# Product keys: tokens loaded ahead of the output table; last pair's output product turned round in two halves

## The edit

Five things are done. The table `up` is asked for after the second pair's tokens. VectorE splits the first pair before it normalises the second. ScalarE runs one square root at the end of the first attention and after the last hidden values of the product keys, so that the table of that function is in place at the next stage's head. The last pair's output product has table chunks stationary and tokens moving, 128 of the 256 tokens at a time (the first 64 of each tile, then the last 64): 64 products for the first half, in batches of 11 between the scatters of steps 4 to 7 and 31 behind the last, and 64 for the second half after the last `weigh`. Its result has features on partitions, so ScalarE copies it to SBUF and TensorE turns it back with 4 transposes before the residual is added.

```diff
@@ -95,7 +95,10 @@
             act.wait_ge(a_ready, k + 1)
             act.activation(root[:], a[:], ACT.Sqrt).then_inc(root_ready, 1)
 
-    return on_vector, on_scalar
+    def table(act):
+        act.activation(root[:], a[:], ACT.Sqrt)
+
+    return on_vector, on_scalar, table
 
 
 def attention(nc, tag, x_in, x_out, mv, ctxT, wqT, wkT, wvT, woT, bmask, ident_d, rope=None, mask=None,
@@ -197,7 +200,7 @@
         av_ready, sum_inv, o_ready, out_ready, res_done, stats = (sem(n) for n in (
             "av_ready", "sum_inv", "o_ready", "out_ready", "res_done", "stats"))
 
-        scale_dve, scale_act = row_scale(nc, ctx, mv, scale, False, tag + "_ln")
+        scale_dve, scale_act, sqrt_table = row_scale(nc, ctx, mv, scale, False, tag + "_ln")
         NCONST = 4 + (4 if rope else 1) + (1 if mask is not None else 0) + (2 if route else 0)
         NXA = 16 * (2 if mask is not None else 1)
 
@@ -539,6 +542,8 @@
             steps(act, step)
             if route:
                 route.exps(act, LAST_BATCH)
+            else:
+                sqrt_table(act)
 
         @block.vector
         def _(dve):
@@ -981,7 +986,9 @@
         h_ready, hid_ready, one_hot, eq_ready, w_ready, weighted = (sem(n) for n in (
             "h_ready", "hid_ready", "one_hot", "eq_ready", "w_ready", "weighted"))
         out_ready, summed, stats = sem("out_ready"), sem("summed"), sem("stats")
-        scale_dve, scale_act = row_scale(nc, ctx, mv, scale, True, "pe_ln")
+        flat_ready, flat_copied = sem("flat_ready"), sem("flat_copied")
+        flat, last_out = xT[:, 0], ps_t
+        scale_dve, scale_act, sqrt_table = row_scale(nc, ctx, mv, scale, True, "pe_ln")
         STEPS = 13
         block = ctx.enter_context(nc.Block())
 
@@ -993,7 +1000,6 @@
             sp.dma_start(x[:], pair_of(x_in, 0)).then_inc(x_loaded, 16)
             for dst, src in ((ident, ident_d), (identh, identh_d), (iota8, iota8_d), (iota, iota_d)):
                 sp.dma_start(dst[:], src).then_inc(consts, 16)
-            sp.dma_start(up[:], up_d).then_inc(up_loaded, 16)
 
             def load(m):
                 sp.wait_ge(y_ready, m)
@@ -1007,6 +1013,7 @@
                 sp.dma_start(pair_of(x_out, m), xo[:]).then_inc(stored, 16)
 
             load(1)
+            sp.dma_start(up[:], up_d).then_inc(up_loaded, 16)
             load(2)
             residual(0)
             for m in range(PAIRS - 3):
@@ -1126,9 +1133,38 @@
                 for p in range(2):
                     step(mm * 2 + p, p)
             step(PAIRS - 2, 0, turns=False)
-            for k in range(NG):
+            EARLY_K = NG // 2
+            edge = EARLY_K * TG
+            spots = [(c, f) for c in range(DC) for f in range(NF)]
+
+            def turned_outputs(c, f, tokens):
+                cols_of = slice(0, edge) if tokens == 0 else slice(edge, P)
+                return pe.matmul(ps_s[:, c, 0:T2].rearrange("p (q t) -> p q t", q=2)[:, :, cols_of],
+                                 up[:, f, c * P:(c + 1) * P],
+                                 hid[:, 1, f, :].rearrange("p (q t) -> p q t", q=2)[:, :, cols_of],
+                                 start=(f == 0), stop=(f == NF - 1))
+
+            for k in range(EARLY_K + 1):
                 weights(PAIRS - 1, k)
-            outputs(PAIRS - 1, 1)
+            pe.wait_ge(sim_ready, 2 * PAIRS)
+            pe.wait_ge(weighted, (PAIRS - 1) * NB + 2 * EARLY_K)
+            for k in range(EARLY_K + 1, NG):
+                for c, f in spots[(k - EARLY_K - 1) * 11:(k - EARLY_K) * 11]:
+                    turned_outputs(c, f, 0)
+                weights(PAIRS - 1, k)
+            for c, f in spots[(NG - EARLY_K - 1) * 11:]:
+                turned_outputs(c, f, 0)
+            pe.wait_ge(weighted, PAIRS * NB)
+            for c in range(DC):
+                for f in range(NF):
+                    last = turned_outputs(c, f, 1)
+                last.then_inc(flat_ready, 1)
+            pe.wait_ge(selT_copied, PAIRS)
+            for c in range(DC):
+                pe.wait_ge(flat_copied, c + 1)
+                for q in range(2):
+                    last = pe.transpose(last_out[:, q, c * P:(c + 1) * P], flat[:, c, q * P:(q + 1) * P], ident[:])
+            last.then_inc(out_ready, 1)
 
         @block.scalar
         def _(act):
@@ -1185,6 +1221,11 @@
                 for p in range(2):
                     step(mm * 2 + p, p)
             step(PAIRS - 2, 0, turns=False)
+            sqrt_table(act)
+            act.wait_ge(x_split, PAIRS)
+            for c in range(DC):
+                act.wait_ge(flat_ready, c + 1)
+                act.activation(flat[:, c], ps_s[:, c, 0:T2], ACT.Copy).then_inc(flat_copied, 1)
 
         @block.vector
         def _(dve):
@@ -1300,14 +1341,14 @@
                     v = hid[:, p, :, q * P + k * TG:q * P + (k + 1) * TG]
                     dve.tensor_tensor(v, v, ps_w[:, q], ALU.mult).then_inc(weighted, 1)
 
-            def finish(m, p):
+            def finish(m, p, src=ps_o):
 
                 dve.wait_ge(out_ready, m + 1)
                 dve.wait_ge(xr_loaded, m * 16 + 16)
                 if not (isinstance(m, int) and m == 0):
                     dve.wait_ge(stored, m * 16)
                 for q in range(2):
-                    dve.scalar_tensor_tensor(xo[:, q, :], ps_o[:, q, :], w_unit[:, p, q:q + 1], xr[:, q, :],
+                    dve.scalar_tensor_tensor(xo[:, q, :], src[:, q, :], w_unit[:, p, q:q + 1], xr[:, q, :],
                                              ALU.mult, ALU.add).then_inc(summed, 1)
                 dve.wait_ge(summed, m * 2 + 2)
                 dve.bn_stats(st[:, 0, :], xo[:, 0, :])
@@ -1341,8 +1382,8 @@
                 dve.scalar_tensor_tensor(x_lo[:, p], xT[:, p], YS, x_hi[:, p], ALU.mult, ALU.subtract).then_inc(x_split, 1)
 
             norm(0)
+            split(0, 0)
             norm(1)
-            split(0, 0)
             winners(0, 0)
             split(1, 1)
             step(0, 0, before=False)
@@ -1352,7 +1393,7 @@
                     step(mm * 2 + p, p)
             step(PAIRS - 2, 0, turns=False)
             step(PAIRS - 1, 1, turns=False, follows=False)
-            finish(PAIRS - 1, 1)
+            finish(PAIRS - 1, 1, last_out)
 
 
 ROW = D + 4
```

## The program it belongs to

```python
x = x + _L0_xattn_ref(_layernorm(x), ctx, ctx, ...)
x = x + _L0_ffn_ref(_layernorm(x), w_q, keys, expert_down, expert_up, norm_w)
x = x + _L1_xattn_ref(_layernorm(x), ctx, ctx, mask, ...)
x = x + _L1_ffn_ref(_layernorm(x), ...)

# _L0_ffn_ref: 8 heads, 64 x 64 = 4096 experts, the best 8 of each head
fs, pk = jax.lax.top_k(all_sc, K)
fi = jnp.take_along_axis(all_idx, pk, axis=-1)
hidden = jax.nn.gelu(jnp.einsum('btd,bthkd->bthk', xn, expert_down[fi]), approximate=False)
hidden = hidden * jax.nn.relu(fs)
return jnp.einsum('bthk,bthkd->btd', hidden, expert_up[fi])
```

## Where the time went without the edit

| | before |
|---|---|
| median of 3 runs | 1774.57 us |
| profiled execution, its own time | 1773.8 us |
| span of its profile | 1772.1 us |
| PE busy | 1630.9 us (92%) |
| DVE busy | 1324.0 us (75%) |
| ACT busy | 674.8 us (38%) |
| product-key stage | about 289 to 1366 us of the span |
| transfer of `up`, 4096 KB, issue to landing | 13.9 us |

### Profiler output for the unedited kernel

One profiled execution on the slowest core, in us unless ns is written; L12 is line 12 of the kernel. 1 busy time (PEld: TensorE's weight loads), 2 busy tenths in 40 slices (PEclk: granted clock), 3 DMA queues, 4 the chain that ended last, 5 costly groups with the idle time before them and its releaser, 6 DMA issues. The chain is left out here.

```text
span 1772.1 us, 46118 instructions
## 1 busy us (share of the span) xinstructions
PE 1630.9 (92%) x18004; PEld 1372.5 (77%) x18004; DVE 1324.0 (75%) x5007; ACT 674.8 (38%) x1826; POOL 132.9 (7%) x181
## 2 busy tenths in 40 slices
PE   2999995899999999999999999999977799999577
PEld 1899993688888888888888888788866688888445
DVE  5566773888888888888888788788892677787544
ACT  1877993422123113213212212312201577766322
POOL 2000000000000000000000000000000211114334
PEclk7999997999999999999999999999988799999779
DMA  8211113000111011011010000000001213223131
GB/s 267 83 47 57 57 52 140 7 2 17 16 32 26 9 32 32 3 31 32 3 32 27 10 18 26 27 2 13 15 2 50 38 56 102 91 80 94 60 118 59
DMA packets 67383, 82.68 MB, mean 47 GB/s; under 512 B 16316, under 2 KB 59014, under 8 KB 66647
## 3 DMA queue, kind: packets, MB, share of 16 engines
q1 hardware_dynamic: 55286, 58.53, 11.7%
q0 software_dynamic: 7712, 16.88, 3.2%
q10 hardware_dynamic: 4160, 4.19, 0.7%
HBM read 59.32 MB, written 25.30 MB: 48 GB/s over the span
## 5 line engine op out<-in xcount | busy, mean ns | idle before, releaser
L1086 PE MATMUL pe_ps_o<-pe_up,pb_hid 128*128 128x256 f32 x2048 | 449.9, 381 | 1.4 <-DVE pb_hid L1301 1.4
L1086 PEld LDWEIGHTS pe_ps_o<-pe_up,pb_hid 128*128 128x128 f32 x2048 | 388.0, 191 | 53.5 <-DVE pb_hid L1301 1.6
L1063 PE MATMUL pe_ps_h<-pe_x_hi,pb_halves 128*128 128x256 f16 x2048 | 357.5, 274 | 1.1 <-ACT pb_hid L1156 1.1
L1156 ACT ACTIVATE pb_hid<-pe_ps_h,pb_back 128x512 f32<-128x512 f32 x256 | 175.9, 687 | 417.2 <-PE pe_ps_h L1063 417.1
L1063 PE MATMUL pe_ps_h<-pe_x_lo,pb_halves 128*128 128x256 f16 x1024 | 279.6, 273 | 0.0
L501 ACT ACTIVATE a_pr<-a_ps_s,a_mx 128x77 f32<-128x77 f32 x1024 | 240.4, 361 | 22.2 <-DVE a_mx L575 20.7
L1301 DVE TENSOR_TENSOR pb_hid<-pb_hid,pe_ps_w 128x512 f32<-128x512 f32 x256 | 164.5, 684 | 100.0 <-PE pe_ps_w L1076 99.5
L1063 PEld LDWEIGHTS pe_ps_h<-pe_x_hi,pb_halves 128*128 128x128 f16 x2048 | 200.5, 98 | 29.7 <-ACT pb_hid L1156 1.4
L399 PE MATMUL a_ps_v<-a_vals_bd,a_pT 128*128 128x136 f32 x1280 | 190.0, 279 | 0.5 <-ACT a_pT L492 0.5
L575 DVE TENSOR_REDUCE a_mx<-a_ps_s 128x4 f32<-128x308 f32 x256 | 121.8, 476 | 91.8 <-PE a_ps_s L373 91.6
L1076 PEld LDWEIGHTS pe_ps_w<-pe_cols,pe_rows 64*128 64x128 f16 x8192 | 131.8, 97 | 69.3 <-issue 69.3
(11 more groups left out here) (240 smaller groups left out, 2147.9 us busy)
## 6 DMA issues: line engine op xcount, KB each, us to landing
slots_d<-in_blank SPq DMA_DIRECT2D x8, 520.0 KB, 10.2
pb_halves<-in_x ACTq DMA_DIRECT2D x4, 1024.0 KB, 14.8
a_xa<-in_x POOLq DMA_DIRECT2D x32, 128.0 KB, 2.3
a_xr<-in_x SPq DMA_DIRECT2D x32, 128.0 KB, 2.1
pb_hid<-in_down SPq DMA_DIRECT2D x1, 4096.0 KB, 18.4
x<-a_xo SPq DMA_DIRECT2D x32, 128.0 KB, 1.7
pe_x<-x SPq DMA_DIRECT2D x16, 256.0 KB, 10.3
pe_up<-in_up SPq DMA_DIRECT2D x1, 4096.0 KB, 13.9
```

Of the source, the lines that this page charges most:

```text
L1063: last = pe.matmul(ps_h[:, g % 2, j, :], w_part[:, c, f, :], x_part[:, p, c, :], start=(c == 0 and n == 0), stop=(c == DC - 1 and n == 2))
L1086: last = pe.matmul(ps_o[:, q, :], hid[:, p, f, q * P:(q + 1) * P], up[:, f, :], start=(f == 0), stop=(f == NF - 1))
L1156: act.activation(hid[:, p, 2 * g:2 * g + 2, :], ps_h[:, g % 2], ACT.Gelu, scale=back[:, 0:1]).then_inc(hid_ready, 1)
```

## Timing with the edit

Run time went down by 0.96%.

The changed kernel takes 1757.58 us (median of 4 runs, 1756.97 to 1758.18) against 1774.49 us for the kernel before in the same measurement: 0.9904 of it, 95% interval 0.9888 to 0.9919. That is 16.9 us, where 18.2 us were forecast. The profiled span went from 1772.1 to 1755.3 us, 16.8 us less.

The account below looks back on a forecast made before the run. PE is busy 92% of the span, but the change acts at the product-key stage's head and tail, where it isn't. Head 10.6, tail 7.3 and second attention 0.3 sum to 18.2 us, so 1756.4 us; range 1751 to 1763 us.

Parts of the forecast that it names:

- Head: Start of the product-key stage: first split no longer waits for the second pair's tokens, 9.3 us, plus square-root table; 10.6 us gained.
- Square-root table: Table loaded before it is needed: 1.3 us off the product-key head, 0.3 us at the second attention's head.
- the 9.3 us of the wait: Product-key head: first pair's split can start near 297.6 instead of 306.9 us, after ScalarE's copy; 9.3 us gained.
- Tail: End of the product-key stage: 66 turned instructions go between scatters, so the stage's end moves from 1363.1 to 1355.8; 7.3 us gained.
- the time of one instruction of 128 columns: Turned output product in the tail: 0.109 us per instruction, from 0.116 us for 136 columns; 14.0 us a half.
- The other side: Tail: PE's clock stays low through the turned product, tail some 13 us longer, 1777 us; held unlikely, slower given 0.01.

## Looking back

### Why the prediction was right, and what was off by a little

**The main cause.** The change made the kernel 16.9 us faster because two stretches in which TensorE or VectorE stood waiting shrank, at either end of the product-key stage. The head, from the stage's first VectorE instruction to the first scatter (the small products that spread a pair's expert weights), shrank by 10.2 us (54.37 to 44.14 us). The tail, from the last pair's first scatter to its residual, shrank by 7.0 us (55.80 to 48.83 us). The 15 pairs between them took 963.77 and 963.64 us. With both orders of the head put back the kernel took 1766.6 us and its head 54.38 us; with the tail put back it took 1763.2 us and its tail 56.93 us. The forecast, 18.2 us from the same two places, had the right mechanism in both and was 1.3 us too high: 0.4 us in the head, 0.3 us in the tail, 0.3 us at the second attention, and the rest outside the change.

**Head, forecast 10.6 us, measured 10.2 us.** The step was that a wait of 10.99 us for the second pair's tokens, queued behind a 4 MB transfer, stood ahead of the first pair's split (into the two fp16 parts that the first similarities need) in VectorE's order of work. It held: the first similarities started 8.12 us after the stage's start instead of 18.35 us. With the early square roots left out, so that only the two reorderings act, the split started 8.41 us after the stage's start instead of 17.61: 9.2 us, where 9.3 were forecast. What the forecast did not say is that either of the two reorderings nearly suffices. With the table asked for first again, the head lost 2.4 us; with VectorE normalising first again, 1.1 us; with both, 10.2 us. The split was behind a chain of two links, and cutting either one freed it from the long wait. What the second cut adds is small: without the late table the winners' search begins 2.8 us later, and without the early split the split waits for a short transfer, of 2.9 us in that trace and 4.1 us in the changed kernel's.

The Trainium skill ("DMA: Bandwidth & Descriptors", Queues, rings and completion order) says that on each DMA engine the descriptors of one issuing queue are consumed in ring order. The traces agree: behind the table the tokens reached VectorE at 306.1 us, whenever they were asked for (293.95 to 295.17 us); asked for ahead of it, they were there at most 4.4 us after the request.

**Square-root table, forecast 1.3 us in the head and 0.3 us at the second attention.** The load is 1.28 us long, but the wait that it stood in shrank by 1.04 us (5.23 to 4.19 us from the first layernorm instruction to the first normalised pair), and by nothing at the second attention (3.74 and 3.75 us). There a transfer of tokens and mask ends the wait: VectorE's wait for it grew from 0.97 to 2.02 us, so what the table gave, the wait took. With both early roots left out the first normalised pair came 1.04 us later again and the first scatter 0.66 us, the clock having risen sooner in that trace; the second attention lost nothing. In the kernel before, the table load at the first head was not on the path either: with both orders of the head put back and the early root kept, the head was 54.38 us, as before. The forecast could add the load to the 9.3 us of the wait, since the change removes that wait too; taken alone the early root would have given nothing. Its size was off: the whole 1.28 us load was counted, and 1.04 us came out, because the load began with the stage and part of it ran beside VectorE's first instruction, for which ScalarE has to wait in any case (the root starts 1.25 us after that instruction before and 0.21 us changed).

The Trainium skill ("ScalarE: Activation LUTs", Table sets: the hidden batching unit) says that cheap functions such as copy are in every table set, so that a copy after the early root loads nothing. The trace agrees: after the root at 1294.85 us two copies follow, at 1338 and 1345 us, and the root of the next stage at 1349.74 us, with no load in between.

**Tail, forecast 7.3 us, measured 7.0 us.** The step was that 66 of the turned product's 256 instructions would run between the scatters and the rest would follow the last weigh, VectorE's last multiplication by the weights. After that weigh VectorE waited 29.8 us before and 21.0 us changed; the last scatter ended 1.8 us later relative to the first one, where 1.7 us were forecast. The overlap is what pays. With the product turned and both halves after the last weigh the tail was 57.35 us, against 56.93 us with the product as it was. Turning alone costs about 2 us: 1.1 us in the product, worked out below, and 1.0 us for the copy and transposes behind it. The two tails lie only 0.4 us apart because the start at the lower clock, reckoned as the product's length less its length at the full rate, cost 1.4 us in the turned kernel and 3.0 us in the other.

That the tail came out so near its forecast is in part luck. From the second batch on a step took 3.70 us where 3.5 us were forecast, and the first batch, at the lower clock, took 3.52 us; in four other kernels with the same tail that batch took 3.43 to 4.80 us, and the tail 48.74 to 50.11 us. With the slowest of them the tail's gain would have been 5.7 us.

Mis-sized was the time of one instruction of 128 columns: 0.109 us forecast, by scaling one of 136 columns; 190 in a row took (21.48 - 0.28) / 189 = 0.112 us, 0.28 us being the length of one. Over the 190 that is 0.6 us, and the last scatter came 0.1 us later than forecast; copy and transposes gave back 0.3 us (1.0 us from the end of the row to the residual, 1.3 us forecast). The tail missed its forecast by 0.3 us. The old product's instructions of 256 columns go at (17.21 - 0.38) / 78 = 0.2158 us, from a row of 79 in the kernel before:

```profile
1284.65 17.21 PE L1086 MATMUL pe_ps_o<-pe_up,pb_hid 128*128 128x256 f32 x79
```

So the turned product, twice as many instructions of half the columns, is 128 x (2 x 0.1122 - 0.2158) = 1.1 us longer for the same work. The Trainium skill ("TensorE: Matmul & The Clock Gate", Wait — 56ns, not 53.3ns?) states about 2.5 ns of fixed cost per matmul at the full clock, 55.6 ns from start to start at 128 columns. Twice that, an estimate from the page's figure for an f32 instruction, is 0.111 us, and the trace shows 0.112 us. But the same doubling at 256 columns makes 2 x (256 / 2.4 + 2.5) = 218 ns, an estimate again, where the trace shows 215.8 ns. So the page's fixed cost does not account for both sizes, and why 128 columns take 0.003 us more than the share of 136 stays open.

**The other side, forecast as unlikely.** The forecast's worst case was TensorE's clock staying at its lower level (1.2 of 2.4 GHz) through the turned product. It did not: the granted clock was 0.66 from 1310 to 1315 us, in the first batch, and 1.00 from 1315 to 1345 us. In the kernel before, the clock was 0.50 from 1330 to 1335 us and 0.80 in the next 5 us, at the start of the product; there the slow start lay on the path (29.68 us for 128 instructions that at 0.2158 us make 27.8 us), now it falls on the first batch beside the scatters. It still delays the tail there, by the 0.8 us that this batch of 22 (3.52 us) takes more than the later ones (2.72 us).

**What stays open.** 0.4 us of the difference between forecast and trace lies in stretches that the change does not touch, and these differ by up to 2.1 us between traces. What decides how long TensorE's clock stays at its lower level in the first batch no run shows, nor whether the overlap needs the turned product. The medians of the runs carry an interval of about 2.8 us either way, so costs of 1 us rest on the traces alone, one for each kernel.

### What to carry to other kernels

When a wait at a stage's head is long, list everything that stands between the late transfer and the first useful product: the queue's order and each engine's own order are separate links, and cutting any one may give nearly all of it. An addend found on the same head, such as a table load, counts only after the wait beside it is gone. A product that waits for the last part of an operand can be started on the part that is ready; here that part was made the moving side, and whether it could stay stationary was not run. The early part must be placed beside work that leaves TensorE idle, since turning the product gives nothing by itself.

### What the runs showed of the hardware

The tail's length follows the moment at which the clock rises, one for one. These are the first batches of turned products beside the scatters of five kernels that are alike there: 3.43, 3.48, 3.52, 4.32 and 4.80 us long for the same 22 instructions; their tails are 48.74, 48.80, 48.83, 49.63 and 50.11 us, each 45.3 us longer than its batch. At the full clock the later batches take 2.72 us. In each case TensorE had done a scatter of 1.89 us in every 3.36 us just before, at the lower level (granted clock 0.50), and worked without a pause from there; where the rise came later, the whole tail was later by as much, because from step 5 on TensorE, not VectorE, sets the pace. Two windows of the kernel with both orders put back show the rise within the second (columns: window, us, PE, PEld, DVE, ACT, POOL busy, granted clock, DMA share, GB/s).

```profile
1320.00:1325.00 5.00, 5.00 (x79) 4.91 (x79) 5.00 (x10) 0.00 (x0) 0.00 (x0) 0.50 0.02 3
1325.00:1330.00 5.00, 5.00 (x95) 4.83 (x93) 2.65 (x5) 0.00 (x0) 0.00 (x0) 0.89 0.02 5
```
